# One preparation block for both weight matrices of a state space layer: shared row slots, shared banks, gamma applied behind the transposes

## The chip, the cores and the metric

The kernel runs on one core of a Trainium2 chip. Five engines work side by side: PE (TensorE, matmuls and transposes into PSUM), VectorE (DVE in the profile), ScalarE (ACT), GpSimd (POOL) and SyncE (SP, which here issues the loads). They meet through semaphores. The metric is the device time of one execution in microseconds; lower is better.

## The reference, cut to what matters

The program is six layers over an input of 8 x 256 rows of 512. The change touches the weights of the first, a state space layer:

```python
zxbca = x @ W_in.T            # W_in: 8224 x 512
...                           # recurrence over 32 heads, D, gate
y = (y - mu) * jax.lax.rsqrt(var + EPS) * gamma + beta
return y @ W_out.T            # W_out: 512 x 2048; gamma, beta: 2048
```

The inner normalisation is folded into the weights: with G = W_out scaled by gamma along its 2048 columns, the output is rstd * (y @ G.T - mu * rowsum(G)) + W_out @ beta. The kernel therefore prepares G turned around, the negated row sums `neg_gw` and the vector `bw` = W_out @ beta, both spread over all 128 partitions.

## The kernel before, in words

All matmuls of the layer run in bf16 with each weight split in two parts, "hi" (rounded) and "lo" (the rest). Both matrices have to be turned around first, 128 x 128 at a time, by PE transposes from fp32 rows into a PSUM bank of 512 columns (a tile); ScalarE copies the bank to "hi", VectorE subtracts "hi" from the bank to get "lo".

`prepare_out_projection` (line 146) does W_out in a block of its own. SP (lines 168 to 172) loads D, then beta and gamma each spread over 128 partitions, then four blocks of 128 rows of 2048. For each block VectorE makes two passes over the 2048 columns: line 250 multiplies by beta and sums (for `bw`), line 253 multiplies by gamma in place and sums (for `neg_gw`). PE (line 211) turns a block only when line 253 is done with it. Eight banks are used in turn. At the end eight small matmuls (line 218) spread the two sums over the partitions, and VectorE keeps them (lines 259, 260).

A barrier of all engines follows, then `prepare_in_projection` (line 264) with its own block for W_in: two slots of row memory, each of four tiles (512 rows of 512), and eight banks. SP loads a slot again as soon as PE has turned its four tiles (lines 287 to 291). PE, ScalarE and VectorE run loops of eight steps over eight tiles (lines 295, 315). The last 32 rows (`rate_rows`) make a small tile. After one more barrier `ssm_layer` begins with the load of x (line 451). Order is the order of the code on each engine and of SP's queue; no planner moves anything.

Of the kernel before, what the change touches and what calls it, by code (L numbers as in the profile page):

```python
# [13 lines left out]
P = 128  # L14
# [131 lines left out]
def prepare_out_projection(k, ctx):  # L146
# [5 lines left out]
    k.d_col = sb("d_col", [P, PAIRS])  # L152
    with ExitStack() as local:
        tmp = lambda name, shape, dt=F32: local.enter_context(nc.sbuf_tensor(name, shape, dt))
        sem = lambda name: local.enter_context(nc.semaphore(name))
        bank = [local.enter_context(nc.psum_tensor(f"out_bank{i}", [P, 512], F32)) for i in range(8)]
        rows = tmp("out_rows", [P, KT, DI])
        gamma_bc, beta_bc, unused = tmp("gamma_bc", [P, DI]), tmp("beta_bc", [P, DI]), tmp("unused", [P, DI], BF16)
        col, d_rows = tmp("fold_col", [P, 2, KT]), tmp("d_rows", [PAIRS, P])
        rows_in, small_in, d_in, d_turned = [sem(f"out_rows_in{o}") for o in range(KT)], sem("small_in"), sem("d_in"), sem("d_turned")  # L160
        pool_step, ident_ready, const_ready = sem("pool_step"), sem("ident_ready"), sem("const_ready")
        beta_sum, weighted, turned, hi_done, lo_done, fold_done, fold_kept = (
            sem(x) for x in ("beta_sum", "weighted", "turned", "hi_done", "lo_done", "fold_done", "fold_kept"))
        block = local.enter_context(nc.Block())

        @block.sync
        def _(sp):
            sp.dma_start(d_rows[:], a["L0_attn_D"].rearrange("(j q) p -> j (q p)", q=2)).then_inc(d_in, 16)
            sp.dma_start(beta_bc[:], a["L0_attn_beta"].partition_broadcast(P)).then_inc(small_in, 16)
            sp.dma_start(gamma_bc[:], a["L0_attn_gamma"].partition_broadcast(P)).then_inc(small_in, 16)  # L170
            for o in range(KT):
                sp.dma_start(rows[:, o, :], a["L0_attn_W_out"][o * P:(o + 1) * P, :]).then_inc(rows_in[o], 16)

        @block.gpsimd
        def _(pool):
# [5 lines left out]
            pool.memset(k.zeros_b[:], 0.0).then_inc(pool_step, 1)  # L181
            pool.wait_ge(pool_step, 6)
# [13 lines left out]
        @block.tensor  # L196
        def _(pe):
            pe.wait_ge(ident_ready, 1)

            pe.wait_ge(d_in, 16)  # L200
            pe.transpose(bank[7][:, 0:PAIRS], d_rows[:], k.ident[0:PAIRS, 0:PAIRS]).then_inc(d_turned, 1)
            for o in range(KT):
                pe.wait_ge(weighted, o + 1)
                for q in range(4):
                    n = 4 * o + q
                    if n == 7:
                        pe.wait_ge(fold_kept, 1)
                    if n >= 8:
                        pe.wait_ge(lo_done, n - 7)
                    for i in range(4):  # L210
                        last = pe.transpose(bank[n % 8][:, i * P:(i + 1) * P],
                                            rows[:, o, (4 * q + i) * P:(4 * q + i + 1) * P], k.ident[:])
                    last.then_inc(turned, 1)

            for w in range(2):
                pe.wait_ge(lo_done, 9 + w)
                for o in range(KT):
                    last = pe.matmul(bank[w][:, o * P:(o + 1) * P], col[:, w, o:o + 1].to_broadcast([P, P]),
                                     k.ident[:], start=(o == 0), stop=(o == KT - 1), skip_group_check=True)
            last.then_inc(fold_done, 1)  # L220

        def tile_parts(n):
            o, q = divmod(n, 4)
            return ([w[:, 4 * q:4 * q + 4, o * P:(o + 1) * P] for w in k.wout],
                    bank[n % 8][:].rearrange("p (j c) -> p j c", j=4))

        @block.scalar
        def _(act):
            for n in range(4 * KT):
                (hi, _), ps = tile_parts(n)  # L230
                act.wait_ge(turned, n + 1)
                act.copy(hi, ps).then_inc(hi_done, 1)

        @block.vector
        def _(dve):
            def split(o):
                for n in range(4 * o, 4 * o + 4):
                    (hi, lo), ps = tile_parts(n)
                    dve.wait_ge(turned, n + 1)
                    dve.wait_ge(hi_done, n + 1)  # L240
                    dve.tensor_tensor(lo, ps, hi, ALU.subtract).then_inc(lo_done, 1)

            dve.wait_ge(d_turned, 1)
            dve.tensor_copy(k.d_col[:], bank[7][:, 0:PAIRS]).then_inc(fold_kept, 1)
            dve.wait_ge(small_in, 32)
            for o in range(KT):
                dve.wait_ge(rows_in[o], 16)
                if o:
                    dve.wait_ge(beta_sum, o)
                dve.scalar_tensor_tensor(unused[:], rows[:, o, :], 1.0, beta_bc[:], ALU.mult, ALU.mult,  # L250
                                         accum_out=col[:, 1, o:o + 1]).then_inc(beta_sum, 1)
                dve.wait_ge(beta_sum, o + 1)
                dve.scalar_tensor_tensor(rows[:, o, :], rows[:, o, :], 1.0, gamma_bc[:], ALU.mult, ALU.mult,
                                         accum_out=col[:, 0, o:o + 1]).then_inc(weighted, 1)
                if o:
                    split(o - 1)
            split(KT - 1)
            dve.wait_ge(fold_done, 1)
            dve.tensor_scalar(k.neg_gw[:], bank[0][:], -1.0, None, ALU.mult).then_inc(fold_kept, 1)
            dve.tensor_copy(k.bw[:], bank[1][:]).then_inc(fold_kept, 1)  # L260

def prepare_in_projection(k, ctx):
    nc, a = k.nc, k.a
    k.win = [ctx.enter_context(nc.sbuf_tensor(f"win_{x}", [P, KT, PROJ], BF16)) for x in ("hi", "lo")]
    GROUP = 4
    STEP = 2 * GROUP
    STEPS = A0 // (STEP * P)
    assert STEPS * STEP * P == A0  # L270
    with ExitStack() as local:
        sem = lambda name: local.enter_context(nc.semaphore(name))
        bank = [local.enter_context(nc.psum_tensor(f"in_bank{i}", [P, 512], F32)) for i in range(STEP)]
        rows = [local.enter_context(nc.sbuf_tensor(f"in_rows{i}", [P, GROUP, DM], F32)) for i in range(2)]
        rate_rows = local.enter_context(nc.sbuf_tensor("rate_rows", [H, DM], F32))
        rows_in, rate_in = [sem("in_rows0_in"), sem("in_rows1_in")], sem("rate_in")
        turned, hi_done, lo_done = sem("in_turned"), sem("in_hi_done"), sem("in_lo_done")
        block = local.enter_context(nc.Block())
        w = a["L0_attn_W_in"]
        w_v = w[0:A0, :].rearrange("(g i p) d -> p g i d", p=P, i=GROUP)  # L280

        @block.sync
        def _(sp):
            sp.dma_start(rate_rows[:], w[A0:PROJ, :]).then_inc(rate_in, 16)
            for s in range(2):
                sp.dma_start(rows[s][:], w_v[:, s]).then_inc(rows_in[s], 16)
            with sp.Fori(1, STEPS) as g:
                for s in range(2):
                    sp.wait_ge(turned, STEP * (g - 1) + GROUP * (s + 1))
                    sp.dma_start(rows[s][:], w_v[:, bass.ds(2 * g + s, 1)].rearrange("p o i d -> p (o i) d")  # L290
                                 ).then_inc(rows_in[s], 16)

        @block.tensor
        def _(pe):
            def step(g, first):
                for i in range(STEP):
                    if i % GROUP == 0:
                        pe.wait_ge(rows_in[i // GROUP], 16 * (g + 1))
                    if not first:
                        pe.wait_ge(lo_done, STEP * (g - 1) + i + 1)  # L300
                    for t in range(KT):
                        last = pe.transpose(bank[i][:, t * P:(t + 1) * P],
                                            rows[i // GROUP][:, i % GROUP, t * P:(t + 1) * P], k.ident[:])
                    last.then_inc(turned, 1)
            step(0, True)
            with pe.Fori(1, STEPS) as g:
                step(g, False)
            pe.wait_ge(rate_in, 16)
            pe.wait_ge(lo_done, STEP * (STEPS - 1) + 1)
            for t in range(KT):  # L310
                last = pe.transpose(bank[0][:, t * H:(t + 1) * H], rate_rows[:, t * P:(t + 1) * P], k.ident[0:H, 0:H])
            last.then_inc(turned, 1)
# [2188 lines left out]
```

## Time and profile before

| | |
|---|---|
| median of three runs | 2742.61 us (2742.22 to 2743.2) |
| profiled execution | 2745.25 us, of which its span is 2743.5 us |
| PE, VectorE, ScalarE, GpSimd busy over the span | 74%, 66%, 43%, 34% |
| both weight preparations | 0 to 117.65 us, 4% of the span |

The profile is of one execution. Busy shares over the span say little of the preparation, which is its first 4%: there the trace is read by stretches and line by line. The clock column (PEclk) is the TensorE clock granted by the throttle: 1.00 is 2.4 GHz, 0.50 is 1.2 GHz.

### The profile page before, as it was taken

The page shows a single profiled execution, that of the slowest core. Times are in us where ns is not written, and L with a number is a line of the kernel's source. Part 1 is how long each engine was busy: PE and PEld are TensorE (multiplying, and loading weights), DVE is VectorE, ACT ScalarE, POOL GpSimd, SP SyncE. Part 2 cuts the span into 40 slices and gives each one's busy share as a digit, 9 for nine tenths or more (in the row PEclk, how much of TensorE's full clock was granted, in tenths as well). Part 3 has the DMA queues.
Part 4 walks back from the last instruction along what each step waited for, and adds up shares of the span by engine and source line. Part 5 has one row for each costly group of instructions (what it writes and reads, how often), then busy time and mean ns, then how long its engine had stood idle before and what let it go on. Part 6 is the DMA issues. An engine that isn't in the chain of part 4 may idle for free. (4 is left out here: it accounts for less than half of the span.)

```text
span 2743.5 us, 53195 instructions
## 1 busy us (share of the span) xinstructions
PE 2039.8 (74%) x17914; PEld 1454.7 (53%) x17914; DVE 1812.7 (66%) x3678; ACT 1181.2 (43%) x2804; POOL 927.6 (34%) x816
## 2 busy tenths in 40 slices
PE   4699999999999999995763579989984222119970
PEld 4587777778787878784321245555542112104530
DVE  6556656575757575764786847777774999963434
ACT  3444443434343434342443237666662544413432
POOL 0044444444444444444221201111212465642226
PEclk8799999999999999998886689989986555559995
DMA  4400000000000000001421310001002143313335
GB/s 186 175 1 1 24 0 23 0 23 0 23 0 23 0 23 0 8 9 62 156 93 69 115 47 9 24 25 46 16 16 78 55 63 84 77 62 104 116 111 191
DMA packets 76369, 146.51 MB, mean 53 GB/s; under 512 B 7511, under 2 KB 17024, under 8 KB 75488
## 3 DMA queue, kind: packets, MB, share of 16 engines
q1 hardware_dynamic: 69520, 126.46, 14.1%
q0 software_dynamic: 6736, 18.66, 2.3%
q8 instruction: 58, 0.95, 0.1%
q14 instruction: 55, 0.45, 0.1%
HBM read 109.60 MB, written 35.49 MB: 53 GB/s over the span
## 5 line engine op out<-in xcount | busy, mean ns | idle before, releaser
L728 POOL TENSOR_TENSOR ys_lo<-y,ys_hi 128x256 bf16<-128x256 f32 x128 | 86.0, 672 | 610.0 <-ACT ys_hi L599 610.0
L131 PE MATMUL bc_ps<-xt_hi,win_hi 128*128 128x256 bf16 x1024 | 279.8, 273 | 0.0
L131 PE MATMUL bc_ps<-xt_lo,win_hi 128*128 128x256 bf16 x1024 | 279.7, 273 | 0.0
L131 PE MATMUL bc_ps<-xt_hi,win_lo 128*128 128x256 bf16 x1024 | 279.6, 273 | 0.0
L723 POOL TENSOR_TENSOR mixs_lo<-mix,mixs_hi 128x768 bf16<-128x768 f32 x128 | 211.0, 1648 | 135.7 <-ACT mixs_hi L595 135.7
L592 ACT ACTIVATE decay<-decay 128x768 f32<-128x768 f32 x128 | 108.2, 845 | 297.3 <-DVE decay L632 297.3
L619 DVE TENSOR_TENSOR xv_lo<-xz_ps,xv_hi 128x256 bf16<-128x256 f32 x128 | 54.2, 423 | 216.4 <-ACT th L590 216.4
L617 DVE TENSOR_TENSOR bc_lo<-bc_ps,bc_hi 128x512 bf16<-128x512 f32 x128 | 88.4, 691 | 138.2 <-ACT bc_hi L587 134.9
L131 PE MATMUL xz_ps<-win_lo,xt_hi 128*128 (+1 forms) x1024 | 178.2, 219 | 0.0
L131 PE MATMUL xz_ps<-win_hi,xt_hi 128*128 (+1 forms) x1024 | 178.2, 219 | 0.0
L131 PE MATMUL xz_ps<-win_hi,xt_lo 128*128 (+1 forms) x1024 | 178.1, 219 | 0.0
L632 DVE SCALAR_TENSOR_TENSOR decay<-e_ps,run_col,far 128x256 f32<-128x256 f32 (+1 forms) x512 | 177.6, 409 | 0.3
L1571 DVE TENSOR_REDUCE at_neg_top<-at_s_ps 128x2 f32<-128x512 f32 (+1 forms) x192 | 123.4, 684 | 62.7 <-PE at_s_ps L1417 59.8
L589 ACT CAST xv_hi<-xz_ps 128x256 bf16<-128x256 f32 x128 | 47.6, 372 | 260.5 <-PE xz_ps L131 260.5
L131 PE MATMUL xz_ps<-xt_hi,win_hi 128*128 128x256 bf16 x512 | 139.7, 273 | 0.0
L131 PE MATMUL xz_ps<-xt_lo,win_hi 128*128 128x256 bf16 x512 | 139.7, 273 | 0.0
L131 PE MATMUL xz_ps<-xt_hi,win_lo 128*128 128x256 bf16 x512 | 139.6, 273 | 0.0
L640 DVE TENSOR_TENSOR mix<-g_ps,decay 128x768 f32<-128x768 f32 x128 | 122.4, 957 | 20.1 <-ACT decay L592 18.8
L1681 POOL TENSOR_TENSOR at_rms<-at_ms,neg_half 128x16 f32<-128x16 f32 x16 | 48.9, 3058 | 235.3 <-DVE at_ms L1607 235.3
L595 ACT CAST mixs_hi<-mix 128x768 bf16<-128x768 f32 x128 | 106.5, 832 | 48.8 <-DVE mix L640 46.8
L1413 PE MATMUL at_s_ps<-at_keys,at_q 32*128 32x512 f32 (+1 forms) x512 | 118.8, 563 | 2.1 <-ACT at_prob_first L1507 1.2
L1507 ACT ACTIVATE at_prob_last<-at_s_ps,at_neg_top 128x256 f32<-128x256 f32 x256 | 118.3, 484 | 0.8
(480 smaller groups left out, 6669.5 us busy)
## 6 DMA issues: line engine op xcount, KB each, us to landing
in_rows<-in_L_attn_W_in_dram SPq DMA_DIRECT2D x16, 1024.0 KB, 5.3
expert_rows<-mo_y SPq DMA_DIRECT2D x39, 256.0 KB, 2.0
out_rows<-in_L_attn_W_out_dram SPq DMA_DIRECT2D x4, 1024.0 KB, 11.4
x_sb<-in_x_dram SPq DMA_DIRECT2D x8, 512.0 KB, 4.5
res<-in_x_dram SPq DMA_DIRECT2D x8, 512.0 KB, 3.8
x_scratch<-res SPq DMA_DIRECT2D x8, 512.0 KB, 2.8
cx_x<-x_scratch SPq DMA_DIRECT2D x8, 512.0 KB, 5.5
cx_c<-in_ctx_dram SPq DMA_DIRECT2D x8, 512.0 KB, 6.3
```

What stands on the lines that cost most here:

```text
L131: last = pe.matmul(out, lhs[i], rhs[j], start=start and n == 0, stop=stop and n == len(PARTS) - 1, skip_group_check=not check)
L592: act.activation(decay[:], decay[:], ACT.Exp, scale=-1.0).then_inc(decay_done, 1)
L595: act.copy(mixs[0][:], mix[:]).then_inc(mix_hi, 1)
L617: dve.tensor_tensor(bc[1][:], flat(bc_ps[:]), bc[0][:], ALU.subtract).then_inc(bc_lo, 1)
L619: dve.tensor_tensor(xv[par][1][:], flat(xz_ps[:, 0:L]), xv[par][0][:], ALU.subtract).then_inc(xv_lo, 1)
L632: last = dve.scalar_tensor_tensor(decay[:, h, lo:hi], e_ps[:, h * L + i * P:(h + 1) * L], r_s, k.far[:, 0:hi - lo], ALU.subtract, ALU.max)
L640: dve.tensor_tensor(mix[:], g_v[:, :, 0:EW], decay[:], ALU.mult).then_inc(mix_done, 1)
L723: pool.tensor_tensor(mixs[1][:], mix[:], mixs[0][:], ALU.subtract).then_inc(mix_lo, 1)
L728: pool.tensor_tensor(ys[1][:], y[:], ys[0][:], ALU.subtract).then_inc(y_lo, 1)
L1413: pe.matmul(ps[:, g * width:(g + 1) * width], q[par][rs, m, i * P:(i + 1) * P], keys[par][rs, m, :, 0:(i + 1) * P], start=(g == 0), stop=F ...
L1507: last = act.activation(prob[i][p % 4][:, h, r, :], ps[:, c0:c0 + w], ACT.Exp, bias=neg_top[p % 4][:, col], accum_out=total[r][par][:, p, ...
L1571: dve.tensor_reduce(neg_top[p % 4][:, 4 * i + 2 * h:4 * i + 2 * h + len(parts)], ps[:].rearrange("p (g c) -> p g c", c=w), AX.X, ALU.max, ...
```

## The change

Both functions become one, `prepare_projections`, with one block. There are four slots of row memory of 128 x 4 x 512 in one ring, for W_out (4 groups) and W_in (16 groups) alike; six banks in one ring for all 81 tiles; and two banks of their own for sums (`gw_ps`) and columns (`col_ps`). W_out is now cut by columns: a group is 512 of the 2048 columns for all 512 rows, and a tile is one pair of heads. Gamma and D arrive as 16 rows of 128 and are turned into columns. Gamma is then a scale per partition, applied by ScalarE when it makes "hi" and by VectorE when it makes "lo". Beta is loaded in quarters into two buffers. The row sums of G are summed by PE from the finished "hi" and "lo" with a matrix of ones, two matmuls after each of the tiles 16 to 31. The loops are written out. `ssm_layer` and all later code are the same.

```diff
+    SLOTS, RING = 4, 6
...
         @block.sync
+            def load_beta(g):
+                if g > 1:
+                    sp.wait_ge(beta_sum, KT * (g - 1))
+                sp.dma_start(beta_bc[g % 2][:], a["L0_attn_beta"][g * DM:(g + 1) * DM].partition_broadcast(P)).then_inc(beta_in[g % 2], 16)
+            for g in range(GROUPS):
+                if g >= SLOTS:
+                    sp.wait_ge(turned, 4 * (g - SLOTS + 1))
+                    if g - SLOTS < OUT_GROUPS:
+                        sp.wait_ge(beta_sum, KT * (g - SLOTS + 1))
+                sp.dma_start(rows[g % SLOTS][:], w_out_v[:, g] if g < OUT_GROUPS else w_in_v[:, g - OUT_GROUPS]).then_inc(rows_in[g % SLOTS], 16)
+                if g < 2:
+                    load_beta(g)
+                elif g == OUT_GROUPS - 1:
+                    load_beta(2)
+                    load_beta(3)
+            sp.dma_start(rate_rows[:], w_in[A0:PROJ, :]).then_inc(rate_in, 16)
...
         @block.tensor
+            def turn(n):
+                g, i = divmod(n, 4)
+                if n >= RING:
+                    pe.wait_ge(lo_done, n - RING + 1)
+                if g == GROUPS:
+                    pe.wait_ge(rate_in, 16)
+                elif i == 0:
+                    pe.wait_ge(rows_in[g % SLOTS], 16 * (g // SLOTS + 1))
...
+            def sum_weighted(j):
+                pe.wait_ge(lo_done, j + 1)
+                for w in range(2):
+                    last = pe.matmul(gw_ps[:], ones_b[:], k.wout[w][:, j, :], start=(j + w == 0), stop=(j == PAIRS - 1 and w == 1))
+                return last
+            for n in range(TILES_ALL):
+                turn(n)
+                if OUT_TILES <= n < OUT_TILES + PAIRS:
+                    last = sum_weighted(n - OUT_TILES)
+            last.then_inc(gw_done, 1)
...
         @block.scalar
-            for n in range(4 * KT):
-                (hi, _), ps = tile_parts(n)
+            act.wait_ge(cols_kept, 2)
+            for n in range(TILES_ALL):
+                (hi, _), ps, scale = tile_parts(n)
                 act.wait_ge(turned, n + 1)
-                act.copy(hi, ps).then_inc(hi_done, 1)
+                if scale is None:
+                    act.copy(hi, ps).then_inc(hi_done, 1)
+                else:
+                    act.activation(hi, ps, ACT.Copy, scale=scale).then_inc(hi_done, 1)
...
         @block.vector
+            def weigh_beta(g):
+                dve.wait_ge(rows_in[g % SLOTS], 16)
+                dve.wait_ge(beta_in[g % 2], 16 * (g // 2 + 1))
+                for o in range(KT):
+                    dve.scalar_tensor_tensor(k.win[1][:, KT - 1, A0 - DM:A0], rows[g % SLOTS][:, o, :], 1.0, beta_bc[g % 2][:], ALU.mult, ALU.mult,
+                                             accum_out=b_part[:, o, g:g + 1]).then_inc(beta_sum, 1)
+                    dve.wait_ge(beta_sum, KT * g + o + 1)
+            for n in range(TILES_ALL):
+                (hi, lo), ps, scale = tile_parts(n)
+                if n % 4 == 0 and n < OUT_TILES:
+                    weigh_beta(n // 4)
+                dve.wait_ge(hi_done, n + 1)
+                if scale is None:
                     dve.tensor_tensor(lo, ps, hi, ALU.subtract).then_inc(lo_done, 1)
+                else:
+                    dve.scalar_tensor_tensor(lo, ps, scale, hi, ALU.mult, ALU.subtract).then_inc(lo_done, 1)
...
+            dve.wait_ge(gw_done, 1)
+            dve.tensor_scalar(k.neg_gw[:], gw_ps[:], -1.0, None, ALU.mult).then_inc(fold_kept, 1)
+            dve.wait_ge(bw_done, 1)
+            dve.tensor_copy(k.bw[:], col_ps[:]).then_inc(fold_kept, 1)
```

VectorE in the W_out stage, before: the two wide passes per row block stand ahead of the "lo" of the block before.

```order
L250 SCALAR_TENSOR_TENSOR unused,fold_col<-out_rows,beta_bc 128x2048 [waits out_rows_in0,small_in]
L253 SCALAR_TENSOR_TENSOR out_rows,fold_col<-out_rows,gamma_bc 128x2048 [waits beta_sum]
L250 SCALAR_TENSOR_TENSOR unused,fold_col<-out_rows,beta_bc 128x2048 [waits beta_sum,out_rows_in1]
L253 SCALAR_TENSOR_TENSOR out_rows,fold_col<-out_rows,gamma_bc 128x2048 [waits beta_sum]
L241 TENSOR_TENSOR wout_lo<-out_bank,wout_hi 128x4x128 [waits hi_done,turned] x4
```

VectorE at the same place after the change (`pr_rows` are the row slots, `pr_bank` the ring of banks):

```order
L299 SCALAR_TENSOR_TENSOR win_lo,b_part<-pr_rows,beta_bc 128x512 [waits beta_in0,pr_rows_in0,cols_kept]
L299 SCALAR_TENSOR_TENSOR win_lo,b_part<-pr_rows,beta_bc 128x512 [waits beta_sum] x3
L310 SCALAR_TENSOR_TENSOR wout_lo<-pr_bank,g_col,wout_hi 128x512 [waits pr_hi_done,beta_sum]
L310 SCALAR_TENSOR_TENSOR wout_lo<-pr_bank,g_col,wout_hi 128x512 [waits pr_hi_done] x3
L299 SCALAR_TENSOR_TENSOR win_lo,b_part<-pr_rows,beta_bc 128x512 [waits beta_in1,pr_rows_in1]
```

The gamma pass is gone, the beta pass has become four narrow ones, and the "lo" of a group stands directly behind them.

PE at the start of W_in, before, after the barrier between the two blocks:

```order
L293 UNCONDITIONAL_BRANCH [waits barrier_Pool_Activation_PE_DVE_SP_release]
L302 MATMUL in_bank<-ident,in_rows 128x128 [waits in_rows0_in]
L302 MATMUL in_bank<-ident,in_rows 128x128 x15
L302 MATMUL in_bank<-ident,in_rows 128x128 [waits in_rows1_in]
L302 MATMUL in_bank<-ident,in_rows 128x128 x15
```

PE at the start of W_in after the change (the last W_out tile, then tiles 16 and 17 with their sums):

```order
L243 MATMUL pr_bank3<-ident,pr_rows3 128x128 [waits pr_lo_done]
L243 MATMUL pr_bank3<-ident,pr_rows3 128x128 x3
L245 MATMUL pr_bank4<-ident,pr_rows0 128x128 [waits pr_rows_in0,pr_lo_done]
L245 MATMUL pr_bank4<-ident,pr_rows0 128x128 x3
L252 MATMUL pr_gw<-wout_hi,pr_ones_b 128x512 [waits pr_lo_done]
L252 MATMUL pr_gw<-wout_lo,pr_ones_b 128x512
L245 MATMUL pr_bank5<-ident,pr_rows0 128x128 [waits pr_lo_done]
```

The barrier is gone, two sum matmuls follow each tile, and every tile now waits for a bank.

SP's loads before and after, up to the W_in groups:

```order
L168 DMA d_rows<-in_L_attn_D_dram 16x128
L169 DMA beta_bc<-in_L_attn_beta_dram 128x2048
L170 DMA gamma_bc<-in_L_attn_gamma_dram 128x2048
L172 DMA out_rows<-in_L_attn_W_out_dram 128x2048 x4
L153 UNCONDITIONAL_BRANCH
```

After the change:

```order
L180 DMA col_rows<-in_L_attn_gamma_dram 16x128
L191 DMA pr_rows<-in_L_attn_W_out_dram 128x4x512
L185 DMA beta_bc<-in_L_attn_beta_dram 128x512
L191 DMA pr_rows<-in_L_attn_W_out_dram 128x4x512
L185 DMA beta_bc<-in_L_attn_beta_dram 128x512
L191 DMA pr_rows<-in_L_attn_W_out_dram 128x4x512 x2
L185 DMA beta_bc<-in_L_attn_beta_dram 128x512 [waits beta_sum] x2
L191 DMA pr_rows<-in_L_attn_W_in_dram 128x4x512 [waits beta_sum,pr_turned] x4
L191 DMA pr_rows<-in_L_attn_W_in_dram 128x4x512 [waits pr_turned] x12
```

The first weight rows stand ahead of beta, and the W_in loads stand behind the two beta loads that wait.

## Rows read from the trace of the kernel before

**Rows 1.** The page, its first line: the span.

```profile
span 2743.5 us, 53195 instructions
```

**Rows 2.** Windows: stretch, its length, PE, PEld, DVE, ACT, POOL busy; PEclk, DMA share, GB/s.

```profile
0.00:41.00 41.00, 16.55 (x81) 15.07 (x81) 29.32 (x35) 10.65 (x17) 2.84 (x16) 0.92 0.37 154
41.00:118.00 77.00, 47.09 (x260) 42.31 (x260) 42.18 (x65) 35.80 (x65) 0.00 (x0) 0.73 0.62 219
```

**Rows 3.** Timeline of the W_out stage: start, duration, engine, line, operation, count.

```profile
10.66 2.29 DVE L250 SCALAR_TENSOR_TENSOR unused<-out_rows,beta_bc 128x2048 bf16<-128x2048 f32 x1 [7.65 <-DMA out_rows<-in_L_attn_W_out_dram]
...
13.00 2.29 DVE L253 SCALAR_TENSOR_TENSOR out_rows<-out_rows,gamma_bc 128x2048 f32<-128x2048 f32 x1
...
15.35 3.68 PE L211 MATMUL out_bank<-ident,out_rows 128*128 128x128 f32 x16 [12.55 <-DVE out_rows L253]
...
19.76 2.48 DVE L241 TENSOR_TENSOR wout_lo<-out_bank,wout_hi 128x512 bf16<-128x512 f32 x4
...
39.84 0.68 DVE L260 COPY bw<-out_bank 128x512 f32<-128x512 f32 x1
```

**Rows 4.** Waits between 0 and 118: who for whom, total, times, longest.

```profile
PE in_bank L302 <- DMA in_rows<-in_L_attn_W_in_dram: 29.9, 14, 7.4
DVE win_lo L334 <- PE in_bank L302: 28.8, 26, 8.6
```

**Rows 5.** Waits of SP's own queue, same stretch.

```profile
SPq L290 <- PE in_bank L302: 54.6, 14, 8.0
```

**Rows 6.** Timeline of PE in the W_in stage, four of its groups.

```profile
46.62 5.84 PE L302 MATMUL in_bank<-ident,in_rows 128*128 128x128 f32 x32 [7.43 <-DMA in_rows<-in_L_attn_W_in_dram]
...
63.06 3.67 PE L302 MATMUL in_bank<-ident,in_rows 128*128 128x128 f32 x16 [0.87 <-DMA in_rows<-in_L_attn_W_in_dram]
...
72.05 1.97 PE L302 MATMUL in_bank<-ident,in_rows 128*128 128x128 f32 x16 [0.45 <-DMA in_rows<-in_L_attn_W_in_dram]
...
112.25 3.59 PE L302 MATMUL in_bank<-ident,in_rows 128*128 128x128 f32 x16 [2.27 <-DMA in_rows<-in_L_attn_W_in_dram]
```

**Rows 7.** Timeline at the end of the preparation: VectorE's last, SP's next.

```profile
116.76 0.89 DVE L334 TENSOR_TENSOR win_lo<-in_bank,win_hi 128x512 f32 x2 [0.16 <-ACT win_hi L326]
117.92 0.38 SPq L451 DMA_DIRECT2D x_sb<-in_x_dram  x1
```

**Rows 8.** Windows with full DMA engines: 8 KB pieces, then 2 KB pieces.

```profile
4.00:15.00 11.00, 0.00 (x0) 0.00 (x0) 4.30 (x3) 0.00 (x0) 0.21 (x1) 1.00 1.01 418
43.00:48.00 5.00, 1.38 (x7) 1.38 (x8) 0.00 (x0) 0.13 (x1) 0.00 (x0) 0.61 0.99 350
74.00:78.00 4.00, 0.90 (x9) 0.90 (x9) 2.23 (x4) 0.99 (x3) 0.00 (x0) 1.00 1.04 390
```

**Rows 9.** The page, DMA issues: count, KB each, median us to landing.

```profile
in_rows<-in_L_attn_W_in_dram SPq DMA_DIRECT2D x16, 1024.0 KB, 5.3
```

**Rows 10.** Groups by form: busy us, mean ns of one; three-operand forms of 512 columns.

```profile
L1066 DVE SCALAR_TENSOR_TENSOR w_ffn_lo<-wa_bank,w_ffn_hi 128x512 bf16<-128x512 f32 x4 | 2.5, 682 | 0.0
L694 DVE SCALAR_TENSOR_TENSOR acc_ps<-neg_gw,st,acc_ps 128x512 f32<-128x512 f32 x16 | 12.0, 749 | 0.3
```

**Rows 11.** Timeline of PE in the layer: matmuls of 512 columns.

```profile
158.47 0.38 PE L131 MATMUL acc_ps<-wout_hi,ys_hi 128*128 128x512 bf16 x1
158.69 0.38 PE L131 MATMUL acc_ps<-wout_lo,ys_hi 128*128 128x512 bf16 x1
```

**Rows 12.** Windows, PE alone: stretch, length, PE busy, PEclk, DMA share, GB/s.

```profile
46.00:50.00 4.00, 3.38 (x16) 0.50 0.72 251
52.00:60.00 8.00, 2.62 (x23) 1.00 0.75 273
62.00:70.00 8.00, 5.89 (x27) 0.50 0.61 210
```

**Rows 13.** Windows, all engines, first pairs of the layer (columns as in rows 2).

```profile
150.00:160.00 10.00, 10.00 (x108) 7.41 (x108) 5.71 (x14) 3.93 (x9) 3.64 (x4) 1.00 0.01 2
```

**Rows 14.** Waits between 0 and 118 that the profile puts down to issue.

```profile
PEld in_bank L302 <- issue: 6.9, 2, 3.5
```

More of the change, by code:

```diff
@@ L142, in prepare_constants, with prepare_projections @@
     k.abs_max = sb("abs_max", [P, B])
-def prepare_out_projection(k, ctx):
+def prepare_projections(k, ctx):
     nc, a = k.nc, k.a
@@ L152, in prepare_out_projection @@
     k.d_col = sb("d_col", [P, PAIRS])
+    k.win = [sb(f"win_{x}", [P, KT, PROJ], BF16) for x in ("hi", "lo")]
+    SLOTS, RING = 4, 6
+    OUT_GROUPS, IN_GROUPS = PAIRS // 4, A0 // (4 * P)
+    GROUPS, OUT_TILES = OUT_GROUPS + IN_GROUPS, PAIRS
+    TILES_ALL = 4 * GROUPS + 1
     with ExitStack() as local:
@@ L155, in prepare_out_projection @@
         sem = lambda name: local.enter_context(nc.semaphore(name))
[L156 to L160, printed above, removed]
@@ L161, in prepare_out_projection @@
-        pool_step, ident_ready, const_ready = sem("pool_step"), sem("ident_ready"), sem("const_ready")
-        beta_sum, weighted, turned, hi_done, lo_done, fold_done, fold_kept = (
-            sem(x) for x in ("beta_sum", "weighted", "turned", "hi_done", "lo_done", "fold_done", "fold_kept"))
+        ring = [local.enter_context(nc.psum_tensor(f"pr_bank{i}", [P, 512], F32)) for i in range(RING)]
+        gw_ps, col_ps = (local.enter_context(nc.psum_tensor(x, [P, 512], F32)) for x in ("pr_gw", "pr_col"))
@@ new lines, in prepare_projections @@
+        rows = [tmp(f"pr_rows{i}", [P, 4, DM]) for i in range(SLOTS)]
+        rate_rows, beta_bc, col_rows = tmp("rate_rows", [H, DM]), [tmp(f"beta_bc{i}", [P, DM]) for i in range(2)], tmp("col_rows", [PAIRS, 2, P])
+        g_col, b_part, b_col = tmp("g_col", [P, PAIRS]), tmp("b_part", [P, KT, OUT_GROUPS]), tmp("b_col", [P, KT])
+        rows_in, beta_in, cols_in, rate_in = [sem(f"pr_rows_in{i}") for i in range(SLOTS)], [sem(f"beta_in{i}") for i in range(2)], sem("cols_in"), sem("rate_in")
+        pool_step, ident_ready, ones_ready = sem("pool_step"), sem("ident_ready"), sem("ones_ready")
@@ L164, in prepare_out_projection @@
+        cols_turned, cols_kept, turned, hi_done, lo_done, beta_sum, beta_total, gw_done, bw_done, fold_kept = (
+            sem(x) for x in ("cols_turned", "cols_kept", "pr_turned", "pr_hi_done", "pr_lo_done", "beta_sum", "beta_total", "gw_done", "bw_done", "fold_kept"))
+        ones_b = tmp("pr_ones_b", [P, P], BF16)
         block = local.enter_context(nc.Block())
+        w_in = a["L0_attn_W_in"]
+        w_in_v = w_in[0:A0, :].rearrange("(g i p) d -> p g i d", p=P, i=4)
+        w_out_v = a["L0_attn_W_out"].rearrange("(o p) (g c) -> p g o c", p=P, g=OUT_GROUPS)
@@ L166, in _ @@
         @block.sync
         def _(sp):
[L168 to L172, printed above, removed]
+            for n, name in enumerate(("D", "gamma")):
+                src = a[f"L0_attn_{name}"]
+                sp.dma_start(col_rows[:, n, :], src.rearrange("(j q) p -> j (q p)", q=2) if n == 0 else src.rearrange("(j p) -> j p", p=P)
+                             ).then_inc(cols_in, 16)
@@ L181, in _ @@
             pool.memset(k.zeros_b[:], 0.0).then_inc(pool_step, 1)
+            pool.memset(ones_b[:], 1.0).then_inc(ones_ready, 1)
             pool.wait_ge(pool_step, 6)
@@ L198, in _ @@
             pe.wait_ge(ident_ready, 1)
-            pe.wait_ge(d_in, 16)
-            pe.transpose(bank[7][:, 0:PAIRS], d_rows[:], k.ident[0:PAIRS, 0:PAIRS]).then_inc(d_turned, 1)
-            for o in range(KT):
[L203 to L220, printed above, removed]
-        def tile_parts(n):
-            o, q = divmod(n, 4)
-            return ([w[:, 4 * q:4 * q + 4, o * P:(o + 1) * P] for w in k.wout],
-                    bank[n % 8][:].rearrange("p (j c) -> p j c", j=4))
+            pe.wait_ge(cols_in, 32)
@@ new lines, in _ @@
+            for n in range(2):
+                last = pe.transpose(col_ps[:, n * PAIRS:(n + 1) * PAIRS], col_rows[:, n, :], k.ident[0:PAIRS, 0:PAIRS])
+            last.then_inc(cols_turned, 1)
+            def turn(n):
[6 more added lines that the diff above has]
+                    pe.wait_ge(rows_in[g % SLOTS], 16 * (g // SLOTS + 1))
+                ps, src = ring[n % RING], rows[g % SLOTS]
+                for t in range(KT):
+                    if g == GROUPS:
+                        last = pe.transpose(ps[:, t * H:(t + 1) * H], rate_rows[:, t * P:(t + 1) * P], k.ident[0:H, 0:H])
+                    elif g < OUT_GROUPS:
+                        last = pe.transpose(ps[:, t * P:(t + 1) * P], src[:, t, i * P:(i + 1) * P], k.ident[:])
+                    else:
+                        last = pe.transpose(ps[:, t * P:(t + 1) * P], src[:, i, t * P:(t + 1) * P], k.ident[:])
+                last.then_inc(turned, 1)
@@ new lines, in _ @@
+            pe.wait_ge(beta_total, 1)
+            pe.wait_ge(cols_kept, 2)
+            for o in range(KT):
+                last = pe.matmul(col_ps[:, o * P:(o + 1) * P], b_col[:, o:o + 1].to_broadcast([P, P]),
+                                 k.ident[:], start=(o == 0), stop=(o == KT - 1), skip_group_check=True)
+            last.then_inc(bw_done, 1)
+        def tile_parts(n):
+            if n < OUT_TILES:
+                return [w[:, n, :] for w in k.wout], ring[n % RING][:], g_col[:, n:n + 1]
+            m = n - OUT_TILES
+            width = P if n < TILES_ALL - 1 else H
+            return ([w[:, :, m * P:m * P + width] for w in k.win],
+                    ring[n % RING][:, 0:KT * width].rearrange("p (t c) -> p t c", t=KT), None)
@@ L234, in _ @@
         @block.vector
         def _(dve):
[L236 to L240, printed above, removed]
-                    dve.tensor_tensor(lo, ps, hi, ALU.subtract).then_inc(lo_done, 1)
-            dve.wait_ge(d_turned, 1)
-            dve.tensor_copy(k.d_col[:], bank[7][:, 0:PAIRS]).then_inc(fold_kept, 1)
-            dve.wait_ge(small_in, 32)
@@ L246, in _ @@
[L246 to L312, printed above, removed]
-        def each_tile(eng, split):
-            with eng.Fori(0, STEPS) as g:
-                for i in range(STEP):
-                    split(STEP * g + i, [x[:, :, bass.ds((STEP * g + i) * P, P)] for x in k.win],
-                          bank[i][:].rearrange("p (t c) -> p t c", t=KT))
-            split(STEP * STEPS, [x[:, :, A0:PROJ] for x in k.win],
-                  bank[0][:, 0:KT * H].rearrange("p (t c) -> p t c", t=KT))
-        @block.scalar
-        def _(act):
-            def split(n, parts, ps):
-                act.wait_ge(turned, n + 1)
-                act.copy(parts[0], ps).then_inc(hi_done, 1)
-            each_tile(act, split)
-        @block.vector
-        def _(dve):
-            def split(n, parts, ps):
-                dve.wait_ge(turned, n + 1)
-                dve.wait_ge(hi_done, n + 1)
-                dve.tensor_tensor(parts[1], ps, parts[0], ALU.subtract).then_inc(lo_done, 1)
-            each_tile(dve, split)
@@ new lines, in _ @@
+            dve.wait_ge(cols_turned, 1)
+            for n, dst in enumerate((k.d_col, g_col)):
+                dve.tensor_copy(dst[:], col_ps[:, n * PAIRS:(n + 1) * PAIRS]).then_inc(cols_kept, 1)
+            dve.wait_ge(cols_kept, 2)
+            def weigh_beta(g):
[5 more added lines that the diff above has]
+                    dve.wait_ge(beta_sum, KT * g + o + 1)
@@ new lines, in _ @@
+            for n in range(TILES_ALL):
[4 more added lines that the diff above has]
+                if scale is None:
+                    dve.tensor_tensor(lo, ps, hi, ALU.subtract).then_inc(lo_done, 1)
+                else:
+                    dve.scalar_tensor_tensor(lo, ps, scale, hi, ALU.mult, ALU.subtract).then_inc(lo_done, 1)
+                if n == OUT_TILES:
+                    dve.tensor_reduce(b_col[:], b_part[:], AX.X, ALU.add).then_inc(beta_total, 1)
@@ L2456, in build_program @@
         with ExitStack() as ssm:
-            prepare_out_projection(k, ssm)
-            prepare_in_projection(k, ssm)
+            prepare_projections(k, ssm)
             ssm_layer(k, rows_of(args["x"]), x1)
```

1 line of the change is left out of this document (added).

## The prediction

> **What bounds the kernel now.** The profiled execution took 2745.25 us, of which the span is 2743.5 [rows 1]; the median of the three timed runs is 2742.61. The two differ by 0.1%, so I work out a number of microseconds from the trace and take it off the median. A difference under about 0.2% (5.5 us) could not be told from no change here.
>
> I looked first at when the state space layer begins, because the change lies wholly before it. The last instruction of the weight preparation ends at 117.65 (116.76 + 0.89), and SP issues the layer's first load at 117.92 [rows 7]; blocks are closed by a barrier on all engines. So whatever the preparation loses or gains goes into the end time one for one, and the other 2625 us keep their code. The preparation has two stages [rows 2].
>
> 0 to 41, W_out. VectorE is busy 29.3 of 41 us and the DMA engines 37%. It does nothing with the weights until 10.66, because the gamma and beta rows spread over 128 partitions (1 MB each) stand ahead of the first weight rows in SP's queue; then each of four row blocks costs two passes of 2.34 (10.66 to 13.00) and four "lo" subtractions of 0.60 to 0.69 (2.48 for four) [rows 3]. PE waits for VectorE's gamma pass, 12.55 the first time.
>
> 41 to 118, W_in. Nobody is full: PE 47 of 77, VectorE 42, DMA 62% [rows 2]. PE waited 29.9 us for row loads and VectorE 28.8 for PE [rows 4]; SP waited 54.6 for PE to free a slot [rows 5]. That is a ring with too few slots: two loads of four tiles, each seen by PE 5.3 after its issue [rows 9]. Eleven groups of four tiles started between 63.06 and 112.25 [rows 6], so 4.47 each, while PE needs 1.97 for 16 transposes at the better pace and 3.67 at the worse.
>
> **The change part by part.** I rebuild the stage from durations, tile by tile; a tile is a bank of 512 columns, 16 for W_out and 64 and a small one for W_in.
>
> Start. The two megabytes ahead of the weights go: gamma arrives as 16 rows, beta in quarters between the groups. Before, 3.15 MB at 418 GB/s [rows 8] filled the time up to 10.66, so data flowed from about 3.1. The first group's load is now issued one place later in SP's queue than beta was (an issue takes 0.4 to 0.5 [rows 7]), so flow from 3.6; its 1.05 MB in pieces of 2 KB goes at 390 GB/s [rows 8], 2.7 us, then a quarter of beta 0.65: VectorE starts at 7.0. ScalarE's table load now stands behind its first wait (1.3 us), but the first "lo" is wanted only at 10, after four beta passes; that covers it.
>
> W_out on VectorE. The gamma passes (4 x 2.3 = 9.2) go; gamma is a per-partition scale in ScalarE's copy and in VectorE's "lo". The beta pass is cut from one of 2048 columns into four of 512: a similar operation of 512 took 0.68 [rows 10], and 0.06 stood between one pass and the next, so 0.74 each, 2.96 per group. The "lo" becomes a three-operand form with a column of scales: 0.75 against 0.68 [rows 10]; at the spacing seen, 0.60 to 0.67, four take 2.6. A group is 5.57, four are 22.3: the last W_out "lo" ends at 29.3. Bounds: 21.8 (spacing 0.60), 24.5 (0.83 and 0.70 each). PE and ScalarE lie under this.
>
> SP's added waits. The third and fourth quarter of beta wait for the sums of groups 0 and 1, and behind them in SP's queue stand all loads of W_in. The fourth passes at 7.0 + 5.57 + 2.96 = 15.5, so the first W_in group lands about 20.8 (5.3 later); PE wants it only when the ring has room, near 24. No cost.
>
> PE's added matmuls. After each of tiles 16 to 31, two of 512 columns sum the weighted W_out (before: eight small ones at the end). They are spaced 0.22 [rows 11], twice that at half the clock. With four transposes (a quarter of 1.97 or 3.67 less the tail of the last one: 0.47 or 0.86 [rows 6]) such a tile costs PE 0.90 or 1.71, against 0.60 on VectorE: for these tiles PE sets the pace. It can begin with tile 18 when "lo" 12 is done, at 27.4. I take 4 us at the worse pace, as after the idle time at 46.62 to 50, then the better one [rows 12]: 14 tiles end at 27.4 + 4.0 + 11.6 x 0.90 = 41.8.
>
> Tiles 32 to 79. The gap between the blocks goes: 40.52 (39.84 + 0.68) to 46.62 in the old trace [rows 3, 6], in which the first W_in load was on its way. Four slots let three loads run ahead. VectorE needs 0.60 per tile, 2.4 per group; DMA 2.7; PE 1.97. The three groups loaded ahead cover the difference for about ten groups: group 11 is issued at 41.8 and lands at 47.1, group 19 lands 8 x 2.7 later at 68.7, while VectorE would want it at 41.8 + 11 x 2.4 = 68.2 or a little later. So VectorE sets the pace with loads just behind: 41.8 + 48 x 0.60 = 70.6, plus 0.9 by which it trails PE, plus 0.5 for the last load. Six banks instead of eight: a tile passes PE, ScalarE and VectorE in about 2.4 us with hand-overs and six hold 3.6 us of work, so the ring is not what waits.
>
> End. The small tile 0.3, then two evictions like line 260's 0.68 [rows 3]: 1.6. PE's beta fold lies under them. Sum: 70.6 + 0.9 + 0.5 + 1.6 = 73.6; I add 1.4 for hand-overs that the rows don't show and say 75. Against 117.65 that saves 42.6: 2742.61 - 42.6 = 2700. VectorE's own floor, with no wait at all after 7.0, is 7.0 + 22.3 + 64 x 0.60 + 1.9 = 69.6, which would be 2694.5.
>
> The clock is where row and rule part. From 46.62 PE ran only transposes of this kind; the granted clock was 0.50 (1.2 GHz) in 46 to 50 and 1.00 (2.4 GHz) in 52 to 60, and 16 transposes then took 1.97 [rows 6, 12]. So transposes alone did raise it. The Trainium skill, "TensorE: Matmul & The Clock Gate", section Part 4: PE-mode transpose, says that transposing does not count as busy in the same way and that the full clock does not engage; by that the sum would be the first rival's below. The trace speaks against it.
>
> **The rivals.**
> Slow clock throughout. For it: in 62 to 70, with transposes going on, the granted clock was 0.50 [rows 12], so the old stage shows both levels in turn. Against it: after 46.62 the clock rose while nothing but transposes ran, and here PE is to wait less between them. At the worse pace tiles 18 to 31 take 14 x 1.71 = 23.9, to 51.3; then 48 x 0.86 = 41.3 to 92.6; with 2 behind, 94.6. Saved 23: 2719.5. The Trainium skill's section named above would lead here.
> Clock in turns, as now. The old stage's 260 transposes took 47.1 us of PE [rows 2], 2.9 per group of 16. Tiles 18 to 31 midway between 14.4 and 23.9, to 46.5; 12 x 2.9 = 34.8 to 81.3; with 2 behind, 83.3. Saved 34: 2708.5.
> Loads behind. If four slots do not keep the DMA full and a group takes 3.0 (350 GB/s, the least of a filled stretch I saw), group 19 lands at 47.1 + 8 x 3.0 = 71.1 and the stage ends about 77: 2702, inside my own range.
> Slower than before. The two loops become straight code, 20 groups long. If PE or VectorE has to wait for its code at every group, the price decides: 42.6 / 20 = 2.1 us per group turns the gain into a loss. The longest waits that the profile puts down to issue in the old stage are 3.5 (two, 6.9 in all) [rows 14]; 20 of them would be 70, so 2770. Against it: the layer's first pairs are straight code too, and there PE did 108 matmuls in 10 us without a gap [rows 13]; VectorE's pace in the preparation asks PE for 16 in 2.4, and the 16 that took 1.97 came without a stop.
> That the change doesn't do what it says: gamma and beta are folded once, before the layer, and what the layer reads has the same shapes, so its time has no reason to move by more than the scatter.
>
> **How the numbers follow.** Forecast (2694 to 2704) 0.62; clock in turns (2704 to 2713) 0.22; slow throughout (2713 to 2724) 0.11; slower than before 0.02; the rest below 2694 or elsewhere among the gains. The predicted time is the forecast's, 2700. A range of 2693 to 2714 leaves out the slow clock, the loss and a little below: about 2 in 10. Faster by over 0.2%: 0.97; within it 0.01; slower 0.02.
>
> **What would show it.** VectorE's first beta pass at 7 (not 10.7); the last W_out "lo" near 29; from there to the end no VectorE gap over 1 us except in tiles 18 to 31; 16 transposes in 2.0 to 2.5 with the granted clock at 1.00 in the last 30 us; DMA share near 1 from about 45 to 68; the layer's first load issued at 75. Wrong would be: clock at 0.50 there (first rival), PE waiting for rows over 10 us in sum (loads behind), issue waits between tiles (loss), or a layer whose own 2625 us moved.

## The result, and the profile after

The changed kernel took 2722.43 us (median of four runs, 2717.95 to 2723.51), the kernel before beside it 2742.9 (2742.22 to 2743.85): ratio 0.9922, 95% interval [0.9905, 0.9939]. It is faster, but by 20.5 us instead of the 42.6 forecast, and outside the range of 2693 to 2714.

The page after, its first line and the DMA queue that loads code (packets, MB, share of 16 engines; before it was 58 packets):

```profile
span 2716.2 us, 52777 instructions
...
q8 instruction: 105, 1.72, 0.3%
```

The profiled execution (2717.95) is the fastest of the four; its span is 27.3 shorter than that of [rows 1].

The preparation after, on VectorE (answers to [rows 3, 7]: start, duration, engine, line, operation, count, what ended the idle time before):

```profile
8.84 0.69 DVE L299 SCALAR_TENSOR_TENSOR win_lo<-pr_rows,beta_bc 128x512 bf16<-128x512 f32 x1 [5.22 <-DMA beta_bc<-in_L_attn_beta_dram]
...
11.78 2.73 DVE L310 SCALAR_TENSOR_TENSOR wout_lo<-pr_bank,g_col,wout_hi 128x512 bf16<-128x512 f32 x4
14.42 0.68 DVE L299 SCALAR_TENSOR_TENSOR win_lo<-pr_rows,beta_bc 128x512 bf16<-128x512 f32 x1
...
28.48 2.73 DVE L310 SCALAR_TENSOR_TENSOR wout_lo<-pr_bank,g_col,wout_hi 128x512 bf16<-128x512 f32 x4
...
42.76 9.66 DVE L308 TENSOR_TENSOR win_lo<-pr_bank,win_hi 128x512 bf16<-128x512 f32 x16 [0.18 <-ACT win_hi L283]
...
72.11 2.68 DVE L308 TENSOR_TENSOR win_lo<-pr_bank,win_hi 128x512 bf16<-128x512 f32 x5 [0.19 <-ACT win_hi L283]
...
75.31 0.68 DVE L316 COPY bw<-pr_col 128x512 f32<-128x512 f32 x1
```

On PE, the first tile that waits for a bank (18), two later tiles with sums, and the first without (answers to [rows 6]):

```profile
29.29 0.66 PE L245 MATMUL pr_bank<-ident,pr_rows 128*128 128x128 f32 x4 [0.98 <-DVE wout_lo L310]
...
39.77 0.60 PE L245 MATMUL pr_bank<-ident,pr_rows 128*128 128x128 f32 x4
...
40.64 0.60 PE L245 MATMUL pr_bank<-ident,pr_rows 128*128 128x128 f32 x4
...
41.51 3.66 PE L245 MATMUL pr_bank<-ident,pr_rows 128*128 128x128 f32 x32
```

Windows of all engines (columns as in [rows 2]), then of PE alone (as in [rows 12]):

```profile
28.00:42.00 14.00, 13.02 (x91) 9.85 (x90) 12.89 (x23) 8.70 (x15) 0.00 (x0) 1.00 0.90 320
42.00:60.00 18.00, 15.23 (x114) 13.61 (x113) 16.74 (x28) 14.36 (x28) 0.00 (x0) 0.91 0.98 354
...
52.00:54.00 2.00, 2.00 (x12) 0.50 1.03 395
54.00:56.00 2.00, 2.00 (x17) 0.83 1.04 392
56.00:75.00 19.00, 13.74 (x115) 1.00 0.69 250
```

Waits between 0 and 76 (answer to [rows 4]):

```profile
DVE win_lo L299 <- DMA beta_bc<-in_L_attn_beta_dram: 5.2, 1, 5.2
PE pr_bank L245 <- DMA pr_rows<-in_L_attn_W_in_dram: 4.7, 4, 1.9
```

SP's first issue of the layer (x), and its first issue of the layer after it; the second fence is the kernel before, where the first issue stands in [rows 7]:

```profile
76.27 0.37 SPq L432 DMA_DIRECT2D x_sb<-in_x_dram  x1
...
1263.32 0.38 SPq L816 DMA_DIRECT2D cx_x<-x_scratch  x1
```

```profile
1290.63 0.38 SPq L835 DMA_DIRECT2D cx_x<-x_scratch  x1
```

Three sums split the difference of the two spans. Preparation: 117.92 to 76.27, 41.65 less (42.6 forecast). State space layer: 1290.63 - 117.92 = 1172.71 before, 1263.32 - 76.27 = 1187.05 after, 14.34 **more**, in code that the change doesn't touch. Everything behind it, up to the end of the span: 1452.87 and 1452.88. The layer gave back a third of the gain.

Where in the layer? Waits between 300 and 1140, in which most passes of its outer loop over the sequences lie; after, then before:

```profile
ACT bc_hi L568 <- PE bc_ps L131: 37.9, 24, 5.7
PEld bc_ps L131 <- issue: 13.9, 7, 2.8
PE bc_ps L131 <- issue: 12.1, 6, 2.5
```

```profile
ACT bc_hi L587 <- PE bc_ps L131: 18.3, 25, 1.5
...
PEld bc_ps L131 <- issue: 1.3, 6, 0.2
```

Packets of code between 500 and 1100, after and before:

```profile
q8 instruction: 37, 0.61, 0.4%
```

```profile
q8 instruction: 2, 0.03, 0.0%
```

PE at a jump back to the top of that loop, after (the second of its jumps) and before; and the windows of PE there, after:

```profile
512.76 0.27 PE L131 MATMUL e_ps<-xt_hi,win_lo 128*32 128x256 bf16 x1
515.19 0.28 PE L131 MATMUL bc_ps<-xt_hi,win_hi 128*128 128x256 bf16 x1 [2.16 <-issue]
...
519.48 0.22 PE L131 MATMUL xz_ps<-win_hi,xt_hi 128*128 128x128 bf16 x1
```

```profile
408.14 0.27 PE L131 MATMUL e_ps<-xt_hi,win_lo 128*32 128x256 bf16 x1
408.35 0.28 PE L131 MATMUL bc_ps<-xt_hi,win_hi 128*128 128x256 bf16 x1
...
410.98 0.22 PE L131 MATMUL xz_ps<-win_hi,xt_hi 128*128 128x128 bf16 x1
```

```profile
515.00:516.00 1.00, 0.81 (x6) 0.73 0.08 16
516.00:517.00 1.00, 1.00 (x6) 0.50 0.00 0
517.00:518.00 1.00, 1.00 (x7) 0.50 0.00 0
518.00:519.00 1.00, 1.00 (x7) 0.56 0.00 0
519.00:520.00 1.00, 1.00 (x16) 1.00 0.06 16
```

These views show one mechanism. Before, the loop runs 600 us with two packets of code; after, with 37, some nine for each pass. At the jump back PE waits for nothing but issue: 2.43 from one start to the next instead of 0.21. Then, at this jump, the granted clock, which was 1.00, falls to 0.50 (1.2 GHz), and the first matmuls of the pass cost 4.29 (515.19 to 519.48) instead of 2.63. Together that is 2.22 + 1.66 = 3.9.

The loop's six passes have five jumps. From the last `e_ps` row ahead of one jump to the same row ahead of the next (behind the fifth jump, to the end of the last pass), the traces give:

| from jump | 1 | 2 | 3 | 4 | 5 |
|---|---|---|---|---|---|
| wait for issue at the jump, after, us | 2.53 | 2.16 | 2.35 | 2.48 | 2.14 |
| pass, before, us | 144.91 | 143.36 | 143.37 | 143.36 | 143.37 |
| pass, after, us | 145.75 | 146.41 | 146.59 | 146.73 | 146.39 |

The five passes are 13.5 us longer, which is nearly all of the layer's 14.3. Four jumps cost 3.0 to 3.4 each, a little less than their own 3.9 to 4.2; the first costs 0.8. There the wait was as long, but the granted clock stayed at 1.00:

```profile
367.01 0.27 PE L131 MATMUL e_ps<-xt_hi,win_lo 128*32 128x256 bf16 x1
369.81 0.28 PE L131 MATMUL bc_ps<-xt_hi,win_hi 128*128 128x256 bf16 x1 [2.53 <-issue]
...
370.00:371.00 1.00, 1.00 (x11) 1.00 0.06 16
371.00:372.00 1.00, 1.00 (x11) 1.00 0.00 0
```

### The profile page after: what moved, and what is told of

It reads as the page before. It is cut to its first block and busy times, and to the rows that moved or that the text cites. A ratio compares the mean times of both kernels' runs of the same rounds, so it can differ in the third digit from the quotient of the medians.

```text
span 2716.2 us, 52777 instructions
## 1 busy us (share of the span) xinstructions
PE 2027.6 (75%) x17939; PEld 1444.9 (53%) x17939; DVE 1805.1 (66%) x3696; ACT 1181.0 (43%) x2804; POOL 926.7 (34%) x817
## 3 DMA queue, kind: packets, MB, share of 16 engines
q8 instruction: 105, 1.72, 0.3%
```

## The experiments

**Theory A** is that PE's code is kept in blocks of 16 KB (1.72 MB in 105 packets), and that the some 430 instructions which the written-out preparation adds on PE have moved the outer loop across one block border too many. The Trainium skill, "Advanced Engine Details and Errata", section ISA Cache, gives lines of 16 KB or 256 instructions and 128 KB on TensorE. Divided, that is eight lines (an estimate from the page's figures); the section also says that there are only two. Two do not agree with the trace of before, where a loop of more than six blocks jumps back without loads (two packets in 600 us); the measurement decides. By my count (a matmul and its weight load are two) a pass is 1743 PE instructions, 6.81 blocks: it can lie in 7 blocks or in 8. The theory says that 7 stay loaded, beside one that is loaded ahead, and that 8 push each other out. **Theory B** is that the weights' other place in memory, or the clock, slows the layer. The layer's time is read as above, between SP's two issues.

Tiny transposes that nobody reads move the loop, behind the first transposes of PE:

```diff
             last.then_inc(cols_turned, 1)
+            for _ in range(39):    # 77, 26, 52 in other runs
+                pe.transpose(gw_ps[0:PAIRS, 0:PAIRS], col_rows[:, 0, 0:PAIRS], k.ident[0:PAIRS, 0:PAIRS])
```

39 of them:

> The changed kernel, and PE makes 39 tiny transposes more (16 x 16 of the gamma rows into the unused sum bank, read by nobody) right behind the first ones, while it would wait for the first weight rows. Theory A, code blocks: in the trace PE's code comes in packets of 16 KB (256 instructions); one pass of the layer's outer loop is 1743 PE instructions, 6.81 blocks. By my count of PE instructions from the program's start the loop begins at 7.91 blocks before and at 9.61 after the change, so it lies in 7 blocks before and in 8 after, and only the first stays loaded. The 39 put it at 9.91, the same place within a block as before. Expected: no loads of code during the middle passes, the layer's 1172.7 us back (from the load of x to the last context load; 1187.0 after the change), total 2702 to 2705. Theory B, data: the weights stand at other addresses and the layer is entered in another state of the clock; 39 instructions change neither, so the layer stays at 1187 and the total at 2718 to 2724.

Measured: 2708.6 us (five runs, 2707.08 to 2714.85), ratio 0.9871 [0.9849, 0.9893]; layer 1249.07 - 75.23 = 1173.84. The page's code queue, and the wait at the top of the loop that had grown:

```profile
q8 instruction: 60, 0.98, 0.2%
```

```profile
PEld bc_ps L131 <- issue: 1.3, 6, 0.2
```

The wait is the one of before the change, the packets are down to 60 (58 before), and the row in which PE itself waited for issue is gone. The 45 packets that went are nine for each of the five jumps. The layer did what A said; the total is 4 us above A's band of 2702 to 2705, and 9 below the low end of B's.

77 of them:

> The same with 77 tiny transposes in place of 39. Theory A: the outer loop begins at 10.21 blocks and lies in 8 blocks again, so the layer is slow again: about 1187 us, waits of PE for code at each pass, total 2718 to 2724 as without any. Theory B: like 39, 2718 to 2724. A theory C, that extra transposes help by themselves (they warm the clock or delay the start of the weight rows), says at least what 39 gave.

Measured: 2723.01 us (four runs, 2720.04 to 2725.02), ratio 0.9919 [0.9894, 0.9944], on the same chip; layer 1260.84 - 75.26 = 1185.58; 105 packets. Slow again: more of the same padding takes the gain away. So a gain from padding as such is out (theory C, that extra transposes help by themselves).

The kernel before with 64, behind its first transpose:

```diff
+            for _ in range(64):
+                pe.transpose(bank[6][0:PAIRS, 0:PAIRS], d_rows[:, 0:PAIRS], k.ident[0:PAIRS, 0:PAIRS])
```

> The kernel before the change, and PE makes 64 tiny transposes more (16 x 16 of the D rows into a bank that is written anew before it is read) at the start. Theory A: the outer loop moves from 7.91 to 8.41 blocks and lies in 8 blocks instead of 7; the layer becomes slower by 14 us or more (1187 instead of 1172.7), the code's queue shows some 105 packets instead of 58, total 2755 to 2762. Theory B: nothing in the data moves, 2743 to 2745.

Measured: 2758.62 us (five runs, 2756.58 to 2764.78), ratio 1.0055 [1.0033, 1.0077]; layer 1303.99 - 118.00 = 1185.99, 13.3 more than without the 64 (14 or more expected); 103 packets. Its waits between 300 and 1140 now have the row that the changed kernel had:

```profile
PE bc_ps L131 <- issue: 11.8, 5, 2.7
```

So the loss needs nothing of the change but the shift. Here no weight moved and the layer became slow; with 39 transposes the weights stayed where the change had put them and it became fast. Theory B has fallen.

How wide is the range? 26 and 52 transposes, one timed run each:

> How wide is the range of places that keep the loop's code loaded? The kernel with 39 tiny transposes, with 26 (each is two PE instructions): the outer loop begins 26 instructions earlier, at 9.81 blocks. A loop of 6.81 blocks lies in 7 of them only from 49 of 256 starting places in a row, and this one and the next run lie 52 apart, with the one that fits between them. Theory A, seven blocks that stay: at most one of the two has the layer at 1171 to 1174 us with some 60 code packets, the other 1185 to 1187 with 103 to 105. If the room were eight blocks or more, both would fit; if it were some other cause tied to the number 39, neither has a reason to.

> The same with 52 tiny transposes: the outer loop begins 26 instructions later than with 39, at 10.02 blocks. Theory A: not both this one and the one with 26 can have the layer at 1171 to 1174 us; whichever is out of the range has 1185 to 1187 and 103 to 105 code packets.

Measured: with 26 the layer took 1249.83 - 75.59 = 1174.24, 60 packets, 2710.25 in all; with 52 it took 1269.09 - 75.78 = **1193.31**, 105 packets, 2728.88. One fits, the other doesn't, as A said; that the layer would be slower than 1187 it had not said. The jump with 52:

```profile
515.66 0.39 PE L131 MATMUL bc_ps<-xt_hi,win_hi 128*128 128x256 bf16 x1 [3.37 <-issue]
```

At the same jump the wait is 3.37 instead of 2.16 (3.1 to 3.6 over the five, against 2.1 to 2.5), so what a jump costs depends on the place too; why was not tried.

The changed kernel and the one with 39, beside each other on one chip:

> The changed kernel itself, beside the next run on one chip, to compare the two directly. Theory A: the layer at 1185 to 1188 us, some 105 code packets, total 0.991 to 0.993 of the kernel before.

> The changed kernel with 39 tiny transposes again. Theory A: the layer at 1171 to 1174 us, some 60 code packets, 12 to 16 us less than the changed kernel of the run before it, total 0.985 to 0.988 of the kernel before. If the gain of the first such run were scatter of that chip, the two agree within 5 us.

Measured: 2718.4 us (2717.03 to 2723.91), ratio 0.9898 [0.9881, 0.9915] (a little below the 0.991 expected), and 2708.29 (2705.24 to 2711.18), 0.9865 [0.9846, 0.9885]; layers 1264.91 - 76.78 = 1188.13 and 1247.38 - 76.44 = 1170.94; 104 and 60 packets. Every run of the second is faster than every run of the first, by 10.1 in the medians, less than the 12 to 16 expected. The layers in the two traces differ by 17.2; the rest behind the layer scatters by more than I had allowed for (1450.8 to 1464.0 over the traces, 1464.0 and 1457.4 for the same kernel with 39).

All traces by where the loop begins:

| kernel | loop begins at block | layer, us | code packets |
|---|---|---|---|
| before | 7.91 | 1172.7 | 58 |
| before + 64 | 8.41 | 1186.0 | 103 |
| after (again) | 9.61 | 1187.1 (1188.1) | 105 (104) |
| after + 26 | 9.81 | 1174.2 | 60 |
| after + 39 (again; with the two further edits below) | 9.91 | 1173.8 (1170.9; 1171.1 and 1171.9) | 60 in all four |
| after + 52 | 10.02 | 1193.3 | 105 |
| after + 77 | 10.21 | 1185.6 | 105 |

The fraction decides whether the loop fits: 0.81 to 0.91 fits, 0.02, 0.21, 0.41 and 0.61 don't. (The border of the blocks lies a constant away from my count's zero, since the program has a beginning that I don't count. The compiled programs put 425 PE instructions between before and after, where this count has 435, so the two rows of before lie 0.04 higher against the others; this changes no row's side.) If eight whole blocks stayed loaded, every place would fit; 1743 instructions in seven blocks fit from 49 places of 256, which agrees with the table. That seven stay is read from this; how PE picks the block to give up no run shows.

The other runs price terms of the sum. Two slots instead of four, 39 transposes:

```diff
-    SLOTS, RING = 4, 6
+    SLOTS, RING = 2, 6
...
-                dve.wait_ge(rows_in[g % SLOTS], 16)
+                dve.wait_ge(rows_in[g % SLOTS], 16 * (g // SLOTS + 1))
```

> The kernel of the run with 39 transposes, with two slots of row memory instead of four (and VectorE's waits for the rows counted accordingly). It prices the term on the slots by itself. Slots theory: with two slots a group of W_in takes again the 4.47 us that it took before the change, instead of 2.4 to 2.7; 16 groups are then some 28 to 33 us longer, the layer's first load comes at 104 to 110 instead of 76, total 2730 to 2738. Other view, that the written-out loop and the missing barrier and passes gave the gain: the first load at 76 to 80, total within 4 us of the run with four slots.

Measured: 2732.42 us (ten runs, 2719.75 to 2741.8), ratio 0.9955 [0.9934, 0.9976]; layer 1272.24 - 101.16 = 1171.1. Two of its groups of W_in on PE, and SP:

```profile
51.19 1.94 PE L247 MATMUL pr_bank<-ident,pr_rows 128*128 128x128 f32 x16 [1.53 <-DMA pr_rows<-in_L_attn_W_in_dram]
...
95.73 1.94 PE L247 MATMUL pr_bank<-ident,pr_rows 128*128 128x128 f32 x16 [2.71 <-DMA pr_rows<-in_L_attn_W_in_dram]
...
101.16 0.37 SPq L434 DMA_DIRECT2D x_sb<-in_x_dram  x1
```

Eleven groups in 44.5 us are 4.05 each (4.47 expected), and the layer's first load comes at 101.16, a little ahead of the 104 to 110 expected. The slots are worth 101.2 - 75.2 = 26 us of the 43 that the preparation gained with these 39 transposes; the other 17 are the rest of the rewrite (117.9 to 101.2), which no run splits further.

PE's sums left out but for the last tile's, so that the row sums are incomplete:

```diff
...
-                if OUT_TILES <= n < OUT_TILES + PAIRS:
+                if n == OUT_TILES + PAIRS - 1:
                     last = sum_weighted(n - OUT_TILES)
```

> The kernel with 39 tiny transposes, without 30 of the 32 matmuls that sum the weighted W_out (only those of the last of its tiles stay, so the row sums lack fifteen sixteenths); 69 tiny transposes, so that the outer loop begins at the same place. It prices the term on PE's added matmuls. By my sum, tiles 18 to 31 then go at VectorE's 0.60 instead of PE's 0.90 and the preparation would be 4 us shorter: the layer's first load at 71. Rival, loads behind: the DMA engines are busy all the time from 28 on, the time won is waited for at the last W_in groups, and the first load stays at 74 to 75. The total moves by no more than 4 us in either case: 2703 to 2709.

Measured: 2705.77 us, ratio 0.9852 [0.9831, 0.9873]. SP's first issue of the layer, and a window:

```profile
73.94 0.37 SPq L434 DMA_DIRECT2D x_sb<-in_x_dram  x1
```

```profile
48.00:68.00 20.00, 14.08 (x117) 12.39 (x115) 18.45 (x30) 15.41 (x31) 0.00 (x0) 1.00 1.01 371
```

The first load comes 1.3 to 2.5 us earlier than in the two traces with 39 transposes and all sums (75.23, 76.44), not 4: the DMA engines are full (share 1.01), and what PE wins early is waited for later. The profile puts most of PE's waits here down to VectorE (5.8 us in seven waits, 2.6 in three to the rows). But the "lo" that PE needs at 54.70, where it had waited 0.77, was done at about 52.4 (the third of the four that VectorE makes from 50.56 in 2.48 us); what was still missing were the rows. The rival of this run, loads behind, is right about this term.

## Why the prediction was wrong, and where it was right

- **The step that failed** is in the first part: "the other 2625 us keep their code", and with it "its time has no reason to move by more than the scatter". The code is the same, its place is not, and the place cost 14.3 us. I had named a layer that moved as what would make the prediction wrong, but gave it no price. With it the profiled executions' sum is 41.65 - 14.34 = 27.3, which is the whole of the difference of the spans. The medians differ by 7 us less: the profiled execution before lies 2.4 above its median, the one after, the fastest of four, 4.5 below. The scatter behind the layer is of that size; I can't place those 7 closer.
- **The rival "slower than before"** had the mechanism, PE waiting for its code, and looked for it in the preparation: straight code, where no such row of size appeared (the one PEld wait of 3.7 stands before the first weight rows, for which PE waited 3.65 at the same time). The wait was at a jump back in the layer's loop. Its bound, 3.5 per wait by [rows 14], was near the mark (2.1 to 3.6); it was times 5 jumps, not 20 groups.
- **Start of VectorE**: 7.0 forecast, 8.84 measured. PE had its rows at 6.98 (6.3 by my sum); VectorE waited 5.2 for the first quarter of beta, which I had put 0.65 behind them and which came 1.9 behind. Full DMA engines were not the reason: their share was 0.65 from 6 to 7 and 0.46 from 7 to 8. Why the quarter came late stays open.
- **W_out on VectorE**: 5.57 per group forecast, 5.58 measured (8.84 to 14.42). The end, 31.2 instead of 29.3, is the later start.
- **Tiles with sums**: 0.90 forecast, 0.87 measured (39.77 to 40.64), end 41.8 forecast, 41.5 measured. Two errors cancel here: tile 18 began 1.9 later than the 27.4 said, and the 4 us at the slow pace did not come (clock 1.00 in 28 to 42). That 41.65 came so near to 42.6 is in part this luck.
- **Tiles 32 to 79**: 0.60 forecast; from 42.76 on, 48 tiles and the small one took 32.0, or 0.66 each, with full DMA engines and 4.7 us of waits for rows: the loads were a little behind rather than just behind. The end, 75 forecast, was 76.27.
- **The clock**: 1.00 from 56 to 75 with transposes and the small matmuls for beta at the end alone, so the old trace was the right guide and the rivals with a slow clock fell; one dip to 0.50 (52 to 54) came after a wait of PE for rows.
- **The chances**: the sign held. The measured time lies in 2713 to 2724, but the 0.11 there stood on a slow clock in the preparation, which did not come; the case that came had no chance of its own.

## What to carry to other kernels

Code that grows or shrinks on an engine moves every loop behind it. Where a long loop on PE nearly fills the loaded code, compare the number of code packets in a stretch of that loop, and the issue waits at its top, before and after; a change that is a clear gain in its own stage can lose a third of it there, and 39 unread transposes in idle time brought most of it back (2708.3 against 2718.4). How many are needed depends on the program: 26 fitted too, 52 and 77 did not. When predicting, give the untouched rest a price if the change alters the instruction count ahead of it.

## What was not expected of the hardware

A loop of 6.81 blocks of code ran on PE without loads in one place and with some nine of 16 KB a pass in another, and the difference was 13 to 20 us of 2720. The Trainium skill, "Runtime: NRT & Kernel Launch", section Instruction fetch mechanics, says that a taken branch to a target outside the window of two pages has to wait for a fetch. The wait at the jump agrees with it (2.1 to 2.7 us, 3.1 to 3.6 in the worst place). The window does not: before the change the same jump, over more than six blocks, took 0.21 us without a load, and the measurement decides.

The wait can cost more than its length. At the jump at 515, after 2.2 us of standing, PE ran at 0.50 from 516 to past 518, 1.66 us more. It need not: at the first jump PE stood 2.5 us (3.1 with 52 transposes) and went on at 1.00. What decides between the two no run shows.
